# Where the second normalised row of a pair comes from: stored by the projections, or computed again in the finishing stage

### Which function is being tuned?

```python
# x: (1, 384, 384, 128) float32
xn   = _ln(_ln_c(x), ln_g, ln_b)              # two layer norms over the last axis (eps 1e-6, then 1e-5)
left  = m * (xn @ Wl + bl) * sigmoid(xn @ Wgl + bgl)
right = m * (xn @ Wr + br) * sigmoid(xn @ Wgr + bgr)
gate  = sigmoid(xn @ Wg + bg)
prod  = einsum('bikc,bjkc->bijc', left, right)
x     = x + (_ln(prod, cg, cb) @ Wo + bo) * gate
t     = x.reshape(1, 384 * 384, 128)
t     = t + ffn(_ln_t(t), ...)                # 64 experts, each takes its 8 best tokens of all
out   = t.reshape(x.shape)
```

### What does the change do?

The scratch tensor of normalised rows keeps only the first row of each pair. The projections no longer store the second row; instead GpSimd copies its scale and shift (3 numbers of each per partition) into two tensors that stay in SBUF. In the finishing stage ScalarE computes the second row again from x with those numbers, three pairs ahead, into its own two buffers, between its work for the first and the second row of a step. x is loaded six pairs ahead instead of four. Two waits on the store of normalised rows go: GpSimd's, and ScalarE's for second rows.

```diff
--- before.py
+++ after.py
@@ -90,7 +90,7 @@
 
     sides_d = nc.dram_tensor("sides_scratch", [2, CG, T, P, NB, IB * CW], F32).ap()
     prod_d = nc.dram_tensor("product_scratch", [C, N, N], F32).ap()
-    xn_d = nc.dram_tensor("normal_scratch", [HALF, P, 2, T, C], F32).ap()
+    xn_d = nc.dram_tensor("normal_scratch", [HALF, P, T, C], F32).ap()
 
     x_rows = x.rearrange("a i (t p) c -> (a i) p t c", t=T)
     out_rows = out.rearrange("a i (t p) c -> (a i) p t c", t=T)
@@ -115,6 +115,8 @@
         bo_bc = sb("bo_bc", [P, C])
         gate_wT = sb("gate_wT", [C, E])
         gate_b2 = sb("gate_b2", [P, 1])
+        x_scale = sb("x_scale", [P, HALF, T])
+        x_shift = sb("x_shift", [P, HALF, T])
         with ExitStack() as early:
             sb, _, _ = tensors(early)
             w_hi = sb("w_hi", [C, 4 * C], F32R)
@@ -123,7 +125,7 @@
             prepare(nc, tensors, ident, w_hi, w_lo, wg_c, wo_c, bo_bc, gate_wT, gate_b2, mask_T,
                     mask, ln_g, ln_b, (Wl, Wr, Wgl, Wgr, Wg), (bl, br, bgl, bgr, bg), cg, cb, Wo, bo,
                     gate_w, gate_b)
-            project(nc, tensors, x_rows, sides_d, xn_d, ident, w_hi, w_lo, mask_T)
+            project(nc, tensors, x_rows, sides_d, xn_d, ident, w_hi, w_lo, mask_T, x_scale, x_shift)
         multiply(nc, tensors, sides_d, prod_d)
         sb, _, _ = tensors(keep)
         cand_v = sb("cand_v", [P, NG, K])
@@ -131,7 +133,7 @@
         exp_sum = sb("exp_sum", [P, NG])
         w1_a = sb("w1_a", [P, GR // 2, EG, H])
         finish_rows(nc, tensors, x_rows, out_rows, prod_d, xn_d, ident, wg_c, wo_c, bo_bc, gate_wT, gate_b2,
-                    cand_v, cand_i, exp_sum, w1_a, weight1)
+                    x_scale, x_shift, cand_v, cand_i, exp_sum, w1_a, weight1)
         experts(nc, tensors, out_tokens, ident, cand_v, cand_i, exp_sum, w1_a, weight1,
                 weight2)
 
@@ -339,7 +341,7 @@
     pool.drain()
 
 
-def project(nc, tensors, x_rows, sides_d, xn_d, ident, w_hi, w_lo, mask_T):
+def project(nc, tensors, x_rows, sides_d, xn_d, ident, w_hi, w_lo, mask_T, x_scale, x_shift):
 
     U = IB
 
@@ -394,8 +396,8 @@
             def keep_normal(pair, j):
 
                 sp.wait_ge(xT_done, pair * 2 + 2)
-                sp.dma_start(xn_d[bass.ds(pair, 1)].rearrange("n p r t c -> p (n r t c)"),
-                             xn[:, 2 * j:2 * j + 2].rearrange("p r t c -> p (r t c)")).then_inc(xn_kept[j], 16)
+                sp.dma_start(xn_d[bass.ds(pair, 1)].rearrange("n p t c -> p (n t c)"),
+                             xn[:, 2 * j:2 * j + 1].rearrange("p r t c -> p (r t c)")).then_inc(xn_kept[j], 16)
 
             def block_of_rows(b, buf):
 
@@ -484,7 +486,6 @@
                 pool.wait_ge(stats_done, row.number(2))
                 after(pool, xn_done, row.number(2 - U))
                 after(pool, xT_done, row.number(2 - U))
-                after(pool, xn_kept[k // 2], row.q * 16)
 
                 norm_scale(pool, st[:, k:k + 2].rearrange("p r t s -> p (r t) s"), s,
                            1.0 + CONV_EPS2, CONV_EPS1 * CONV_EPS2, minus_half)
@@ -495,6 +496,8 @@
                 at = 2 * T - 1
                 pool.tensor_scalar(xn[:, k + 1, T - 1, :], xin[:, k + 1, (T - 1) * C:T * C],
                                    s[:, 3, at:at + 1], s[:, 5, at:at + 1], ALU.mult, ALU.add).then_inc(xn_pool, 1)
+                pool.tensor_copy(x_scale[:, bass.ds(row.group(2), 1), :], s[:, 3, T:].rearrange("p (r t) -> p r t", t=T))
+                pool.tensor_copy(x_shift[:, bass.ds(row.group(2), 1), :], s[:, 5, T:].rearrange("p (r t) -> p r t", t=T))
 
             def step(row):
                 if (row + AHEAD_STATS).exists() and row.k % 2 == 0:
@@ -543,7 +546,8 @@
                 k = row.k
                 act.wait_ge(scale_done, row.group(2, 1))
                 after(act, xT_done, row.number(1 - U))
-                after(act, xn_kept[k // 2], row.q * 16)
+                if k % 2 == 0:
+                    after(act, xn_kept[k // 2], row.q * 16)
                 s = small[:, k // 2]
                 for t in range(T - k % 2):
                     at = k % 2 * T + t
@@ -708,13 +712,13 @@
 
 
 def finish_rows(nc, tensors, x_rows, out_rows, prod_d, xn_d, ident, wg_c, wo_c, bo_bc, gate_wT, gate_b2,
-                cand_v, cand_i, exp_sum, w1_a, weight1):
+                x_scale, x_shift, cand_v, cand_i, exp_sum, w1_a, weight1):
 
 
     U = 2 * GROUP
 
 
-    LOAD, PRODUCT, LOAD_X, TURN, WEIGH = 8, 7, 4, 2, 1
+    LOAD, PRODUCT, LOAD_X, NORM, TURN, WEIGH = 8, 7, 6, 3, 2, 1
     ADD, RECORD, NORM1, TURN1, LOGITS, SEARCH, PLACES, EXPS = 1, 2, 8, 10, 11, 12, 13, 14
     BATCH = 4
     XN, LOAD_XN = 4, 5
@@ -726,7 +730,8 @@
         sb, pb, sem = tensors(stack)
         prodT = [sb(f"prodT{n}", [C, 2, N]) for n in range(U)]
         xin = sb("x3", [P, U, 2, T * C])
-        xn = sb("xn3", [P, XN, 2, T, C])
+        xn_0 = sb("xn3_0", [P, XN, T, C])
+        xn_1 = sb("xn3_1", [P, 2, T, C])
         xnT = [sb(f"xnT{n}", [C, N]) for n in range(4)]
         gates = sb("gates3", [P, 2, 2, T * C])
         branch = sb("branch", [P, 2, 2, T * C])
@@ -752,6 +757,7 @@
         st_set = sem("p3_st")
         w1_in = sem("p3_w1")
 
+        xn_done = sem("p3_xn")
         xn_in = [sem(f"p3_xn_in{n}") for n in range(XN)]
         scales_done = sem("p3_scales")
         x1_done = sem("p3_x1")
@@ -810,8 +816,8 @@
             def load_normal(pair):
 
                 after(sp, xT_done, pair.number(2 - 2 * XN, 2))
-                sp.dma_start(xn[:, pair.k % XN].rearrange("p h t c -> p (h t c)"),
-                             xn_d[bass.ds(pair.number(), 1)].rearrange("n p h t c -> p (n h t c)")
+                sp.dma_start(xn_0[:, pair.k % XN].rearrange("p t c -> p (t c)"),
+                             xn_d[bass.ds(pair.number(), 1)].rearrange("n p t c -> p (n t c)")
                              ).then_inc(xn_in[pair.k % XN], 16)
 
             def step(pair):
@@ -904,10 +910,14 @@
         @block.tensor
         def _(pe):
             def tokens(pair, h):
-                pe.wait_ge(xn_in[pair.k % XN], pair.group(XN, 1) * 16)
+                if h == 0:
+                    pe.wait_ge(xn_in[pair.k % XN], pair.group(XN, 1) * 16)
+                else:
+                    pe.wait_ge(xn_done, pair.number(1))
                 after(pe, xcp_done, pair.number(h, 2))
+                row = (xn_0[:, pair.k % XN], xn_1[:, pair.k % 2])[h]
                 for t in range(T):
-                    last = pe.transpose(ps_x[:, t * P:(t + 1) * P], xn[:, pair.k % XN, h, t, :], ident[:])
+                    last = pe.transpose(ps_x[:, t * P:(t + 1) * P], row[:, t, :], ident[:])
                 last.then_inc(xT_done, 1)
 
             def product(pair, h):
@@ -966,6 +976,16 @@
 
         @block.scalar
         def _(act):
+            def normalise(pair):
+
+                act.wait_ge(x_in[pair.k], pair.group(U, 1) * 16)
+                after(act, xT_done, pair.number(-2, 2))
+                for t in range(T):
+                    last = act.activation(xn_1[:, pair.k % 2, t, :], xin[:, pair.k, 1, t * C:(t + 1) * C],
+                                          ACT.Identity, bias=x_shift[:, bass.ds(pair.number(), 1), t],
+                                          scale=x_scale[:, bass.ds(pair.number(), 1), t])
+                last.then_inc(xn_done, 1)
+
             def tokens(pair, h):
                 act.wait_ge(xT_done, pair.number(h + 1, 2))
                 after(act, g_done, pair.number(h - 3, 2))
@@ -1006,13 +1026,15 @@
                     for stage, at in ((gate, weigh), (tokens, turn), (tokens1, back)):
                         if at.exists():
                             stage(at, h)
+                    if h == 0 and (pair + NORM).exists():
+                        normalise(pair + NORM)
                 if (pair - LOGITS).exists():
                     expert_logits(pair - LOGITS)
                 ended = pair - EXPS
                 if ended.exists() and ended.k % GROUP == GROUP - 1:
                     exponentials(ended)
 
-            steps(act, step, HALF, U, TURN, first=2, more=8)
+            steps(act, step, HALF, U, NORM, first=2, more=8)
 
         @block.vector
         def _(dve):
```

### Where does the old version spend its time?

How to read it: one execution, slowest core, us unless ns; L and a number is a source line. 1 busy time by engine, 2 the same in 40 slices (tenths; PEclk the granted TensorE clock), 3 DMA queues, 4 the chain that set the end, 5 groups by cost and what they waited for, 6 DMA issues and landing times. The chain is left out here.

```text
span 2975.6 us, 75996 instructions
## 1 busy us (share of the span) xinstructions
PE 2748.2 (92%) x17591; PEld 2317.7 (78%) x17591; DVE 2501.6 (84%) x7426; ACT 1956.2 (66%) x4347; POOL 1610.4 (54%) x3825
## 2 busy tenths in 40 slices
PE   6999999999999389999999879999999999999925
PEld 4777777777777289999999878888888888888713
DVE  5999999999999367777777679999999999999942
ACT  4999999999999355555555336666666666666620
POOL 4777777777777100000000157777777777777850
PEclk9999999999999799999999889999999999999967
DMA  4999999999999998999999699989999989998636
GB/s 128 278 317 315 314 318 322 315 315 315 316 316 315 305 341 330 358 358 364 367 363 363 205 350 280 267 270 270 269 270 269 270 270 269 270 272 267 197 125 230
DMA packets 916814, 867.03 MB, mean 291 GB/s; under 512 B 26054, under 2 KB 814028, under 8 KB 904460
## 3 DMA queue, kind: packets, MB, share of 16 engines
q1 hardware_dynamic: 865036, 790.22, 84.0%
q10 hardware_dynamic: 51200, 75.51, 6.8%
q0 software_dynamic: 512, 0.53, 0.1%
HBM read 487.99 MB, written 377.75 MB: 291 GB/s over the span
## 5 line engine op out<-in xcount | busy, mean ns | idle before, releaser
L458 DVE SCALAR_TENSOR_TENSOR stage<-ps_w,mask_T,gates 128x256 f32 (+1 forms) x1152 | 501.5, 479 | 70.3 <-ACT gates L565 55.7
L526 PE MATMUL ps_w<-w_hi,xT_hi 128*128 128x512 f32 x1152 | 506.0, 439 | 0.4 <-DVE xT_lo L445 0.4
L667 DVE TENSOR_TENSOR lo<-raw,hi 128x1152 fp32r<-128x1152 f32 x256 | 336.2, 1355 | 202.1 <-ACT hi L635 144.4
L635 ACT ACTIVATE hi<-raw 128x1152 fp32r (+1 forms) x256 | 304.9, 1242 | 283.2 <-PE ps_p L703 233.8
L844 POOL TENSOR_TENSOR x<-branch,x 128x384 f32<-128x384 f32 x384 | 376.4, 1002 | 147.7 <-DVE branch L1051 127.0
L527 PE MATMUL ps_w<-w_lo,xT_hi 128*128 128x512 f32 x1152 | 455.2, 395 | 0.0
L528 PE MATMUL ps_w<-w_hi,xT_lo 128*128 128x512 f32 x1152 | 454.8, 395 | 0.0
L699 PE MATMUL ps_p<-hi 128*128 128x384 f32 x1152 | 393.0, 341 | 65.6 <-DVE lo L667 62.2
L565 ACT ACTIVATE gates<-ps_w 128x256 f32<-128x256 f32 x1152 | 403.1, 382 | 74.7 <-PE ps_w L528 56.0
L977 ACT ACTIVATE gates<-ps_g 128x384 f32<-128x384 f32 x384 | 188.9, 492 | 368.6 <-PE ps_g L925 367.4
L550 ACT ACTIVATE xn<-xin,small 128x128 f32<-128x128 f32 x960 | 409.0, 490 | 9.7 <-POOL small L493 9.7
(11 more groups left out here) (182 smaller groups left out, 5839.8 us busy)
## 6 DMA issues: line engine op xcount, KB each, us to landing
sides_scratch<-stage SPq DMA_DIRECT2D x144, 1024.0 KB, 7.2
raw<-sides_scratch SPq DMA_DIRECT2D x96, 1536.0 KB, 8.4
xin<-in_x_dram SPq DMA_DIRECT2D x192, 384.0 KB, 4.9
normal_scratch<-xn SPq DMA_DIRECT2D x192, 384.0 KB, 6.8
product_scratch<-prod ACTq DMA_DIRECT2D x128, 576.0 KB, 8.3
prodT<-product_scratch SPq DMA_DIRECT2D x192, 384.0 KB, 3.7
xn<-normal_scratch SPq DMA_DIRECT2D x192, 384.0 KB, 3.5
x<-in_x_dram SPq DMA_DIRECT2D x192, 384.0 KB, 4.5
```

Source lines behind the costliest of these rows:

```text
L458: dve.scalar_tensor_tensor(stage[:, bass.ds(buf, 1), t, :, :, ii // 2, :, ii % 2].rearrange("p b s g c -> p (b s g) c"), ps_w[tile][:, 0:2 ...
L526: pe.matmul(dst[:], hi[:, at], w_hi[:], start=True, stop=False)
```

### How fast was the old version?

| | before |
|---|---|
| median of 3 runs | 2973.49 us (2971.76 to 2976.18) |
| the profiled execution | 2977.3 us, span 2975.6 us |
| granted TensorE clock, mean | 0.968 |
| TensorE / VectorE / ScalarE / GpSimd busy | 92% / 84% / 66% / 54% of the span |
| DMA | 867.03 MB, mean 291 GB/s |
| stores of normalised rows | 192 of 384.0 KB |
| loads of normalised rows | 192 of 384.0 KB |

### What did the forecast say?

The prediction took GpSimd's serial chain to set the projections' pace after the change, with TensorE and VectorE full in the finishing stage. It summed 2973.5 + 63 (copies) - 4 - 4 (lighter DMA) = 3028 us, range 2995 to 3080.

### Faster or slower?

The edit cost 0.56% of the run time.

The changed kernel takes 2992.08 us (median of 5 runs, 2989.19 to 2994.90) against 2975.45 us (5 runs, 2971.76 to 2979.39): a ratio of 1.0056, 95% interval 1.0044 to 1.0069. The profiled execution took 2993.41 us, with a span of 2991.7 us.

A forecast was written before the change was run, and what follows sets the result against it.

The forecast's parts named there:

- a serial chain nearly as long as the stage's pace: Projections: GpSimd begins pairs 4.96 us apart, its chain as long as TensorE's pair, so added copies make it set the pace.
- The price of the copies: Projections: two GpSimd copies add about 0.32 us per pair, perhaps up to 0.6; 0.33 us net taken.
- All of it on the path: Projections: 192 pairs x 0.33 = 63 us, all lengthening the kernel, since GpSimd then sets the pace.
- nearly no slack: Projections: GpSimd's next pair begins 4.96 us later without any wait in front, so its chain matches TensorE's pair.
- The lighter DMA queue: 192 of 1536 KB per pair less; saves perhaps 4 us at projections' end and 4 us at finishing stage's start.
- ScalarE's three normalisations per pair: Finishing stage: three of 490 ns, 1.47 us per pair, fit into ScalarE's gate waits of 1.92 us per pair.
- The rival: Copies cost nothing in GpSimd's gaps; lighter queue saves 10 us before products and as much at finishing: 2953 us; faster 0.09.
- The total: Whole kernel: 2973.5 + 63 - 4 - 4 = 3028 us, range 2995 to 3080; slower 0.87.

### Why the forecast had the mechanism right and the size wrong

The main cause is shown: the two small copies per pair that the change gives to GpSimd in the projections. GpSimd works through a serial chain for each pair of rows; without the copies (scale and shift of second rows set once, to 1 and 0, so this kernel leaves out the right numbers) the changed kernel takes 2974.82 us, as long as the kernel before (ratio 0.9996, 0.9985 to 1.0008), with them 2992.08 us (1.0056), with twice as many 3040.69 us (1.0215). The copies alone, put into the kernel before, cost it 27 us (3002.17 us against 2974.75).

- That GpSimd, busy in only 648.70 of 880.00 us, is a serial chain nearly as long as the stage's pace, and that the copies would make it the pacemaker: right. After the change GpSimd no longer waits for any other engine at the start of a pair, and a pair takes 5.072 us instead of 4.952.
- The price of the copies, 0.33 us net per pair: a little high. With two copies against none, the shortest interval between pairs rose from 4.77 to 5.03 us, 0.26 us, and two copies more added 0.249 us to the mean; the column chosen at run time showed no price in the trace, since each copy lasted 0.18 us and the next instruction began 0.13 to 0.14 us after its start.
- "All of it on the path", since the chain had "nearly no slack": here the forecast failed. It took an interval of 4.96 us between two pairs, with no wait listed at the second, for the length of the chain. The shortest interval of the stage, 4.77 us, shows that the chain can be shorter, and the mean was 4.952 us. Most of the 0.18 us between them was slack: idle time of 0.12 us per pair was listed in front of the pair's first instruction between 200 and 960 us, the rest stood there unlisted. Not all of the 0.18 us was slack, for with the two copies, where GpSimd waits for no other engine, the mean still lies 0.04 us above the shortest interval (5.072 against 5.03). So of 0.26 us per pair about 0.14 us filled slack, and only what was left lengthened the stage: 0.12 us by the means, 191 x 0.12 = 23 us instead of 63.
- The lighter DMA queue, 4 us at the end of the projections and 4 us at the start of the finishing stage: neither came. TensorE's pause between projections and products was 53.73 us before and 54.34 after, and its pause before the finishing stage 7.30 us before and 7.85 after. In the kernel without the copies, which stores and loads as little as the changed one, the first of these pauses was 53.62 us, a pair took the same 4.952 us, and the whole time was that of before. So the part of the DMA traffic that the change takes away, with the share at 1.04 in the projections of before, held up nothing there.
- ScalarE's three normalisations per pair in the finishing stage fit into its waits: right. Between 1800 and 2700 us its busy time rose from 577.92 to 747.69 us, and TensorE did 7102 matmuls instead of 7103.
- The rival, that the copies run in GpSimd's gaps and cost nothing: true of about half of their time, 0.14 of 0.26 us. With scale and shift moved by one copy, the kernel takes 2977.78 us (1.0006, 0.9995 to 1.0017), which can't be told from before.
- The total: the 23 us of the projections are more than the 16.6 us measured. TensorE ended the projections 21 us later, not 23, as its last row came 10.3 us after GpSimd's last work instead of 12.7. The other 4 us are not assigned. From the products' first matmul to the end the profiled executions took 1926.8 us before and 1921.3 us after. Kernels whose work there is of the same kind as the changed one's took 1927.2 us with no copies, 1928.7 with one and 1923.5 with four, so this stretch differs by 7 us between single executions and does not follow the number of copies. Scatter is likely, but it was not settled.

The Trainium skill, page "Perfetto Trace Analysis", section "Identifying the Most-Contended Engine", says that the busy share of matmuls is no good measure of how near TensorE is to its limit, since they are pipelined. The traces agree that it misleads: TensorE read 877.50 of 880.00 us busy while GpSimd set its pace, and the sign was the number of matmuls, 4162 instead of 4256. The same section of the Trainium skill takes the busy share on GpSimd for a fair measure of how close that engine is to its roofline. Here the measurement decides otherwise: GpSimd set the pace at 676.91 of 880.00 us, 77%, as its chain of dependent small operations has pauses in it, three of 0.2 us or a little less listed in nearly every pair.

### What carries over to other kernels?

Before you add work to an engine that runs a serial chain, find the slack of that chain: take the shortest interval between two rounds, not a typical one, and compare it with the mean. Work up to nearly that difference is hidden, and beyond it every round pays in full: here the difference was 0.18 us, and about 0.14 us was hidden. One copy of all six numbers cost 3 us in all, within the noise of these runs, two copies of three numbers 17 us, and two further ones 49 us. In this case the pacemaker showed by the lack of waits in front of its round's first instruction and by the count of the other engines' instructions per time, not by a busy share. And put traffic that is taken from a queue which reads full at nothing until an experiment shows that something waits for it.

### What did the runs show of the hardware?

- A delay of 0.15 us between two GpSimd operations can stand in a timeline without any wait beside it. In the kernel before, the step from a pair's normalisation of the last tile to the next pair's first instruction was 0.45 us at 302.06 and 0.60 us before 610.96, both with nothing listed; at 605.34 it was 0.66 us, 0.20 us of that listed.
- A GpSimd copy of 128x3 numbers lasted 0.18 to 0.19 us, but in a chain that waits for nobody it lengthened the round by 0.125 us, since the next operation starts before it ends: two more copies made a pair 5.321 us instead of 5.072.
- A DMA share of 1.04 at 317 GB/s in the projections of the kernel before did not mean that taking traffic away would help: in the changed kernel without the copies, at 0.93 and 277 GB/s, a pair of rows took the same 4.952 us.
